# Setup order, row matmuls and weight slices of a four-stage routed transformer kernel

## The chip, the cores and the metric

The kernel runs on one core of a Trainium2 chip. The metric is the device time of one execution in microseconds (us). A profiled execution has a span, from its first to its last instruction, and a time of its own, which also holds the little that lies around the span. TensorE is called PE here, VectorE DVE, ScalarE ACT, GpSimd POOL; SP is SyncE, which issues most of the DMAs.

## What is computed

128 sequences of 64 tokens with 256 features pass four layers. Cut to what matters:

```
def reference(x, expert, time, bias, safety, cond, mask, ...):      # x: 128 x 64 x 256
    # A: routed expert (8 of them), one per sequence
    h = gelu(x @ Wi[expert] + bi[expert]);  y = layernorm(h @ Wo[expert] + bo[expert] + x) * gamma[expert] + beta[expert]
    # B: adaptive layer norm, attention with 16 heads and a bias, feed forward
    emb = silu(sin_emb(time)) @ W_ada + b_ada          # sin_emb: sine and cosine of time * 40 * freq
    z = layernorm(y) * (1 + emb[:, :256]) + emb[:, 256:]
    z = z + attention(z, bias, mask) @ Wo + bo;  z = z + ffn(layernorm(z) * g2 + beta2)
    # L2: gated low-rank response, on the output of B
    U, V = gram_schmidt(U), gram_schmidt(V);  basis = U @ V.T
    z = z + gate(mean(z), safety) * ((z @ basis) @ basis.T[:, :32] @ resp_w.T + resp_b + safety_bias)
    # C: one of three small MLPs by cond, or nothing, then a layer norm
    return layernorm(z + mlp[cond](z)) * gamma + beta
```

## The kernel before, in words

All matmuls of float32 data are made of three fp32r matmuls: both operands are split into a rounded high part (a copy into an fp32r tile) and the rest, the low part (whole minus high, the helper `low`, L1353), and high x high, high x low and low x high are added up in PSUM (`passes`, L354 to L356). Four sequences of one expert make a tile of 256 tokens; the trace has 34 such tiles in stage A.

**Setup (L395 to L468, L594 to L668, L974 to L992, L1235 to L1348, L1792 to L1794).** SP issues the loads one after the other in the order of the code: constants, indices, the columns of biases, U and V, the time steps, W_ada, b_ada, the small tensors, the bias rows (1.4 MB, spread to all partitions), three expert rows of 1 MB each, then Wi and Wo of the first expert, and, once the routing table is there (`route_ready`), the x of the first tile and the masks. DVE works through the routing twice, `which` 0 (experts) and 1 (conditions), then the transposed small weights, then, once the rows have come, the bias rows of later stages (`resp_rows`, `out_rows`), then the time embedding (L1321 to L1338, 24 operations, each with a semaphore that the next one waits for). ACT makes sine and silu of it, PE multiplies it with W_ada (L627), DVE adds b_ada (L1341) and signals `emb_done`, on which SP stores it to DRAM (L454). After that SP issues seven fills of a DRAM buffer (L460), the first piece of stage B's weights (L465), and `a_next(0)`, the x of the second tile (L420).

**Stage A.** PE: `hidden` for eight column blocks f (fc1, 48 matmuls), then `tokens_out` for eight chunks c (fc2, 48 matmuls); at c == 3 it transposes the x of the next tile (`a_turn`, L634). After f == 3 a plain float32 matmul (L677) picks one column of U and V with `sel` for one step of Gram-Schmidt. ACT: gelu of fc1 (L1006), a square with a sum (L1012), the layer norm's scaling of the tile before (L986), the high part of the next x (L992). DVE, `a_tile`: `sel`, the residual and statistics of the tile before (`finish`), high and low part of the hidden layer (`split_hidden`), the Gram-Schmidt step (`gs_dot`, `gs_step`), the low part of the next x. POOL: base of the residual, gain and offset, a piece of stage B's weights (L1782, L1784). At the start of an expert the staged weights are split: pieces 0 and 1 (Wi) by DVE alone (`a_weight`, L1422 and L1353), pieces 2 and 3 (Wo) by ACT (high, L1001) and POOL (low, L1790). PE waits for the first piece before f == 0.

**From A to B.** SP loads two raw pieces of stage C's weights (L504, 0.77 MB each), stores the last tile (L437), waits until it has landed, loads x, the embedding rows and the bias of the first step. DVE finishes Gram-Schmidt, ACT and PE make the response matrix. ACT and DVE split the three raw pieces of stage C's weights (`raw_high` L1026, `raw_low`) among the first steps of B.

**Stage B** is a pipeline of 32 steps; in step i each engine works on tiles i + 2 to i - 3 in an order written out by hand (`b_step` of each engine). **Stage C** is not touched but for its wait for the weights.

Of the kernel before, what the change touches and what calls it, by code (L numbers as in the profile page):

```python
# [17 lines left out]
I32 = mybir.dt.int32  # L18
# [68 lines left out]
RAW = WC_COLS // 3  # L87
# [36 lines left out]
def build(nc, inp, const, out):  # L124
    ctx = ExitStack()
    with ctx:
# [21 lines left out]
        warm = sb("warm", [P, 1])  # L148
# [30 lines left out]
        last_of = sb("last_of", [1, 2, A_TILES + 1], I32)  # L179
# [40 lines left out]
        rstd1 = sb("rstd1", [P, PAIRS])  # L220
        minus_half = sb("minus_half", [P, PAIRS])
# [65 lines left out]
        wrap = hflat[:, 1664:1920].rearrange("p (a n) -> p a n", a=2)  # L287
        w_ada = ada
        piece = ada[:, :, :].rearrange("p a d -> p (a d)")[:, 0:PIECE]
        b_ada = xm[:, :, :].rearrange("p a d -> p (a d)")  # L290
# [3 lines left out]
        sel = sb("sel", [2 * R, 2, R])  # L294
# [18 lines left out]
        def bank(n, shape=None, **kw):  # L313
# [3 lines left out]
        names = """const_in idx_in rows_in small_in  # L317
# [3 lines left out]
            gs_sel gs_row gs_norm2 gs_dot gs_norm gs_step gs_done  # L321
            m_ps m_sb m_hi_ready m_ready vblk_zero
            a_w_in a_w_hi a_w_lo a_x_in a_xT a_xh a_xl a_xb a_fc1 a_gelu a_hi a_split a_fc2 a_res a_stat a_var
            a_rstd a_shift a_norm a_gain a_y a_out blank_xb blank_ps raw_in raw_hi raw_lo c_filled b_w_in b_w_hi b_w_lo a_w_last a_w_mid
# [12 lines left out]
        hid_flat = hid[:, :, :].rearrange("p f t -> p (f t)")  # L337
# [4 lines left out]
        raw_cols = [slice(n * RAW, (n + 1) * RAW) for n in range(3)]  # L342
        raws = [hid_flat[:, 0:RAW], stage[:, 1, 0:RAW], hid_flat[:, 0:RAW]]
# [14 lines left out]
        def w_piece(n):  # L358
# [8 lines left out]
            return hi[v], lo[v], staged[v]  # L367

# [24 lines left out]
        def _(sp):  # L393
# [7 lines left out]
            sp.dma_start(tstep[:, :], inp["itok_B_34_63"].partition_broadcast(P)).then_inc(s["small_in"], 16)  # L401
            sp.dma_start(w_ada[:, :, :], inp["L1_cond_W_ada"].rearrange("(c p) n -> p c n", p=P)).then_inc(s["small_in"], 16)
            sp.dma_start(b_ada, inp["L1_cond_b_ada"].partition_broadcast(P)).then_inc(s["small_in"], 16)
# [7 lines left out]
            for n in range(len(EROWS)):  # L411
                sp.dma_start(erows[:, n, :, :], inp["erows_packed"][n].partition_broadcast(P)).then_inc(s["rows_in"], 16)
# [124 lines left out]
            def b_step(i):  # L537
# [7 lines left out]
                if among(i, 2):  # L545
                    b_load_ada(i + 2)
# [1415 lines left out]
```

## Time and profile before

| what | us |
|---|---|
| three runs | 1732.07, 1734.15, 1736.98 (median 1734.15) |
| the profiled execution, its own time | 1731.34 |
| its span | 1729.5 |
| PE busy in the span | 1558.5 (90%) |
| DVE, ACT, POOL busy | 1291.3, 959.0, 900.0 |

The profile has several views. The page gives busy times and the DMA issues with their sizes and time to landing. A table of windows gives the busy time of each engine in stretches of the span. The timeline lists instructions with start, duration and, in brackets, how long the engine sat idle before and what ended it. The chain of waits follows the end of the span back to what released each step.

### The profile page before, as it was taken

What the parts mean: (1) busy time and instruction counts of PE and PEld (TensorE: products, weight loads), DVE (VectorE), ACT (ScalarE), POOL (GpSimd) and SP (SyncE); (2) the same over time, 40 slices, a digit from 0 to 9 for tenths busy, and PEclk for the clock granted to TensorE, in tenths of its full rate; (3) what the DMA queues carried; (4) which work ended last, traced back from release to release, by engine and by line L of the source; (5) the groups of instructions that cost most, each with busy time, mean ns of one, the idle gap of its engine ahead of it and who ended that gap; (6) DMA issues with size and microseconds to landing.
All of it is one profiled execution on the core that took longest, in us unless ns stands there. A gap on an engine that the chain in (4) does not pass through costs nothing.

```text
span 1729.5 us, 47918 instructions
## 1 busy us (share of the span) xinstructions
PE 1558.5 (90%) x15349; PEld 1477.1 (85%) x15350; DVE 1291.3 (75%) x2747; ACT 959.0 (55%) x1780; POOL 900.0 (52%) x794
## 2 busy tenths in 40 slices
PE   2899989998994599999999999999999999688996
PEld 1889989988893499999999999999999998677895
DVE  5888888888884568787777777787878786378765
ACT  1554455455541466666666666656565666356664
POOL 0555554555553465656556565656565653055433
PEclk9999999999996799999999999999999999889998
DMA  7421221222114333343434343424243431034322
GB/s 215 131 92 44 91 92 52 92 92 88 46 46 122 79 69 69 78 73 73 74 71 77 68 82 64 89 57 91 56 90 63 86 67 20 20 101 115 93 62 65
DMA packets 235432, 136.43 MB, mean 79 GB/s; under 512 B 155760, under 2 KB 223626, under 8 KB 234890
## 3 DMA queue, kind: packets, MB, share of 16 engines
q1 hardware_dynamic: 226153, 127.14, 31.7%
q10 hardware_dynamic: 9248, 8.92, 1.8%
q8 instruction: 15, 0.25, 0.1%
q14 instruction: 16, 0.12, 0.0%
HBM read 107.16 MB, written 28.84 MB: 79 GB/s over the span
## 4 chain that ended last, share of the span: by engine, by line
PE 65%; DVE 15%; issue 9%; ACT 3%; POOL 2%; DMA 1%; ACTq 1%; DVEq 1%; SPq 1%; POOLq 0%
PE ps L354 18%; PE ps L356 16%; PE ps L355 16%; PE ps L763 5%; PE ps L634 4%; DVE ht_h L1570 3%; PE ps L737 2%; DVE hid_h L1358 2%; PE ps L751 2%; DVE hid_l L1353 2%; DVE ht_l L1353 1%; DVE stats L1366 1%; ACT ps L1153 1%; POOL rstd L1895 1%; PE ps L817 1%
## 5 line engine op out<-in xcount | busy, mean ns | idle before, releaser
L1353 DVE TENSOR_TENSOR hid_l<-hid,hid_h 128x512 fp32r<-128x512 f32 x264 | 194.0, 736 | 96.2 <-ACT hid_h L1078 90.6
L354 PE MATMUL ps<-xh,wc_hi 128*128 128x256 f32 x720 | 216.9, 301 | 37.5 <-DVE xl L1353 20.1
L356 PE MATMUL ps<-xh,wc_lo 128*128 128x256 f32 x720 | 207.8, 289 | 0.0
L355 PE MATMUL ps<-xl,wc_hi 128*128 128x256 f32 x720 | 207.6, 288 | 0.0
L354 PE MATMUL ps<-wc_hi,hid_h 128*128 128x256 f32 (+1 forms) x680 | 196.4, 289 | 6.2 <-DVE hid_l L1353 6.2
L1742 POOL TENSOR_TENSOR rstd<-vare,minus_half 128x2 f32<-128x2 f32 x99 | 72.5, 732 | 241.0 <-DVE vare L1375 241.0
L354 PEld LDWEIGHTS ps<-xh,wc_hi 128*128 128x128 f32 x720 | 141.7, 197 | 61.6 <-issue 22.1
L355 PE MATMUL ps<-wc_lo,hid_h 128*128 128x256 f32 (+1 forms) x680 | 192.3, 283 | 0.0
L356 PE MATMUL ps<-wc_hi,hid_l 128*128 128x256 f32 (+1 forms) x680 | 192.1, 283 | 0.0
L1845 POOL TENSOR_TENSOR stage<-stage,amax 128x1024 f32<-128x1024 f32 x64 | 122.3, 1910 | 115.5 <-DVE amax L1532 115.5
L1823 POOL TENSOR_TENSOR stage<-stage,maskf 128x1024 f32<-128x1024 f32 x64 | 165.2, 2599 | 3.1 <-DMA stage<-fside_Bx16xSxS 3.1
L354 PE MATMUL ps<-ht_h,wb_hi 128*128 128x256 f32 x512 | 151.2, 295 | 12.5 <-DVE ht_l L1353 12.5
L354 PE MATMUL ps<-wb_hi,hid_h 128*128 128x256 f32 x512 | 153.9, 301 | 0.0
L355 PE MATMUL ps<-ht_l,wb_hi 128*128 128x256 f32 x512 | 144.8, 283 | 0.0
L356 PE MATMUL ps<-ht_h,wb_lo 128*128 128x256 f32 x512 | 144.5, 282 | 0.0
L356 PE MATMUL ps<-wb_hi,hid_l 128*128 128x256 f32 x512 | 144.4, 282 | 0.0
L355 PE MATMUL ps<-wb_lo,hid_h 128*128 128x256 f32 x512 | 144.4, 282 | 0.0
L355 PEld LDWEIGHTS ps<-xl,wc_hi 128*128 128x128 f32 x720 | 142.1, 197 | 0.0
L356 PEld LDWEIGHTS ps<-xh,wc_lo 128*128 128x128 f32 x720 | 141.8, 197 | 0.0
L354 PEld LDWEIGHTS ps<-wc_hi,hid_h 128*128 128x128 f32 x680 | 130.1, 191 | 8.6 <-DVE hid_l L1353 8.0
L1006 ACT ACTIVATE hid<-ps,cols 128x256 f32<-128x256 f32 x272 | 110.8, 473 | 41.5 <-PE ps L356 40.9
L356 PEld LDWEIGHTS ps<-wc_hi,hid_l 128*128 128x128 f32 x680 | 130.1, 191 | 0.0
(274 smaller groups left out, 5143.1 us busy)
## 6 DMA issues: line engine op xcount, KB each, us to landing
stage<-fside_Bx16xSxS SPq DMA_DIRECT2D x128, 256.0 KB, 5.0
ada<-emb_dram SPq DMA_DIRECT2D x128, 128.0 KB, 2.8
xin<-x SPq DMA_DIRECT2D x144, 64.0 KB, 2.1
l_out<-yout SPq DMA_DIRECT2D x35, 256.0 KB, 2.3
out<-stage SPq DMA_DIRECT2D x140, 64.0 KB, 1.9
shared<-l_out ACTq DMA_DIRECT2D x34, 256.0 KB, 2.8
stage<-L_cond_Wi SPq DMA_DIRECT2D x8, 1024.0 KB, 5.0
stage<-L_cond_Wo SPq DMA_DIRECT2D x8, 1024.0 KB, 7.5
```

Of the source, the lines that this page charges most:

```text
L354: pe.matmul(o, lhs[0], rhs[0], start=first, stop=False)
L355: pe.matmul(o, lhs[0], rhs[1], start=False, stop=False)
L356: return pe.matmul(o, lhs[1], rhs[0], start=False, stop=last)
L634: last = pe.transpose(dst[:, c, p * P:(p + 1) * P], src[:, p, c * P:(c + 1) * P], ident)
L737: last = pe.matmul(scores[b2 * S:(b2 + 1) * S, r, n * S:(n + 2) * S] .rearrange("q (h k) -> q h k", h=2), qt[r * 32:(r + 1) * 32, c, t0:t0 ...
L763: last = pe.matmul(pv_ps[p][b2 * S:(b2 + 1) * S, c * 4 + r, :], prob_t[:, p * KC + c, r, b2 * S:(b2 + 1) * S], vblk[:, p, b2, c * 4 + r, : ...
L1006: last = act.activation(hid[:, f, :], ps[:, 1 + f // 2, (f % 2) * TQ:(f % 2 + 1) * TQ], ACT.Gelu, bias=cols[:, bass.ds(e * FC + f, 1)])
L1353: return dve.tensor_tensor(out_t, whole, high.bitcast(F32), ALU.subtract)
L1570: dve.tensor_copy(ht_h[:, :, :], ht[:, :, :]).then_inc(s["b_hth"], 1)
L1742: pool.tensor_tensor(to[:, :], of[:, :], minus_half[:, :], ALU.pow).then_inc(sem_rstd, 1)
L1823: pool.tensor_tensor(v, v, maskf[:, p:p + 1, :].to_broadcast([P, NH, S]), ALU.add)\
L1845: pool.tensor_tensor(v, v, amax[:, p, :].rearrange("q (h o) -> q h o", o=1).to_broadcast([P, NH, S]), ALU.subtract).then_inc(s["b_sub"], 1)
```

## The change

- **Loads.** Wi of the first expert goes ahead of the small tensors, Wo behind them; the expert rows and bias rows are loaded behind the first tile's x. The time steps have a semaphore of their own.
- **Engines in the setup.** The time embedding moves from DVE to POOL, with each two-operation step in two instructions. The copies of transposed weights and U, V out of PSUM move from DVE to ACT, and small bias operations to POOL. A gelu of one column is put ahead of stage A. The bias rows are made after stage A. The routing of conditions is multiplied on PE after the small transposes, and its last three operations are gone.
- **Stage A.** The row matmul becomes two fp32r matmuls of `sel` with high and low part of U and V, moved from f == 3 to f == 5. High parts of the hidden chunks 2 and 3 move from DVE to ACT, and so do those of the weight pieces 0 and 1, whose low parts DVE makes at the end of the expert before. Two small DVE operations of the Gram-Schmidt step become tensor_scalar.
- **A to B.** The first x is loaded half by SP and half by ACT's queue, the first embedding rows and bias by ACT's queue.
- **Stage C's weights** are loaded in 32 slices of 144 columns, one in each step of B, and split by ACT and DVE there.

```
@@ setup, SP
+            sp.dma_start(tstep[:, :], inp["itok_B_34_63"].partition_broadcast(P)).then_inc(s["time_in"], 16)
+            sp.dma_start(stage[:, 0, :].rearrange("p (k n) -> p k n", k=KC),
+                         inp["L0_cond_Wi"][0].rearrange("(k p) n -> p k n", p=P)).then_inc(s["a_w_in"], 16)
...
+            sp.dma_start(stage[:, 1, :].rearrange("p (k n) -> p k n", k=FC),
+                         inp["L0_cond_Wo"][0].rearrange("(k p) n -> p k n", p=P)).then_inc(s["a_w_in"], 16)
...
             sp.wait_ge(s["route_ready"], 1)
+            load_quad(sp, slots(sp, src_i, 0, 0, B - 1), x_rows, s["a_x_in"])
+            for n in range(len(EROWS)):
+                sp.dma_start(erows[:, n, :, :], inp["erows_packed"][n].partition_broadcast(P)).then_inc(s["rows_in"], 16)
+            sp.dma_start(rows[:, :, :], inp["rows_packed"].partition_broadcast(P)).then_inc(s["rows_in"], 16)
@@ A to B, SP
-            load_raw(1)
-            sp.wait_ge(s["a_split"], apart(sp, n_a * (FC // 2)))
-            load_raw(0)
             a_store(n_a)
+            first = slots(sp, slot_i, 0, 0, A_SLOTS - 1, 2)
             sp.wait_ge(s["a_out"], apart(sp, (n_a + 1) * 16))
+            load_quad(sp, [n + QS for n in first], l0_out, s["b_x_in"])
@@ stage B, SP, between the loads of x and of the embedding rows
+            def b_load_w(i):
+                sp.wait_ge(s["c_w_lo"], i if isinstance(i, int) else apart(sp, i))
+                sp.dma_start(wc_in[:, :], inp["wc"][:, bass.ds(i * SLICE, SLICE)]).then_inc(s["c_w_in"], 16)
@@ PE
+            route(1)
+            pe.wait_ge(s["route_ready"], 2)
             a_turn(0)
+            pe.wait_ge(s["setup_act"], 3)
+            for c in range(KC):
+                last = pe.matmul(bank(6), wrap[:, c, :], w_ada[:, c, :], start=(c == 0), stop=(c == KC - 1))
...
-                        if f == 3:
+                        if f == 5:
                             pe.wait_ge(s["gs_sel"], apart(pe, g + 1))
-                            pe.matmul(ps[0:2 * R, 6, 0:D], sel[:, :, :], uvt[:, :], start=True, stop=True)\
+                            pe.wait_ge(s["gs_low"], apart(pe, g + 1))
+                            pe.matmul(ps[0:2 * R, 6, 0:D], sel[:, :, :], uvt_h[:, :], start=True, stop=False)
+                            pe.matmul(ps[0:2 * R, 6, 0:D], sel[:, :, :], uvt_l[:, :], start=False, stop=True)\
                                 .then_inc(s["gs_row"], 1)
@@ ACT
+            act.activation(warm[:, 0:1], k("freq"), ACT.Gelu)
             a_xhi(0)
...
-                act.wait_ge(s["a_fc2"], g0)
-                for n in (2, 3):
+                for n in range(4):
+                    if n == 2:
+                        act.wait_ge(s["a_fc2"], g0)
...
+                    act.wait_ge(s["gs_step"], g + 1)
+                    act.activation(uvt_h[:, :], uvt, ACT.Copy).then_inc(s["gs_high"], 1)
...
+                        if f >= 5 and f % 2 == 1:
+                            j = f // 2
+                            act.wait_ge(s["a_gelu"], g * (FC // 2) + j + 1)
+                            act.activation(hid_h[:, 2 * j:2 * j + 2, :], hid[:, 2 * j:2 * j + 2, :], ACT.Copy)\
+                                .then_inc(s["a_hi2"], 1)
@@ ACT, after the last tile of A: embedding rows, two of the four loads of x, the bias; then
             act.wait_ge(s["m_ps"], 3)
             act.activation(m_hi[:, :, :], bank(3, "p (c n) -> p c n", c=KC), ACT.Copy).then_inc(s["m_hi_ready"], 1)
@@ ACT, stage B, ahead of b_act_ctx
+            def b_act_w(i):
+                act.wait_ge(s["c_w_in"], i * 16 + 16)
+                act.activation(wc_hi[:, bass.ds(i * SLICE, SLICE)], wc_in[:, :], ACT.Copy).then_inc(s["c_w_hi"], 1)
@@ DVE, a_tile
+                dve.wait_ge(s["gs_step"], g + 1)
                 gs_select(g)
                 finish("a", g, xb[:, :, :], 1e-12)
+                dve.wait_ge(s["gs_high"], g + 1)
+                low(uvt_l[:, :], uvt, uvt_h[:, :]).then_inc(s["gs_low"], 1)
...
+            with dve.Fori(0, E - 1) as e:
+                a_tiles(e)
+                a_weight(e + 1, 0)
+                a_weight(e + 1, 1)
+            a_tiles(E - 1)
@@ DVE, stage B, after b_ln1
+            def b_weight_low(i):
+                dve.wait_ge(s["c_w_hi"], i + 1)
+                v = bass.ds(i * SLICE, SLICE)
+                low(wc_lo[:, v], wc_in[:, :], wc_hi[:, v]).then_inc(s["c_w_lo"], 1)
@@ POOL, setup: 24 operations of this kind
+            for n, by in enumerate((-TURN1, -TURN2, -TURN3)):
+                then(pool.tensor_scalar(turned_by, turns, by, None, ALU.mult))
+                then(pool.tensor_tensor(wrap, turned_by, wrap if n else both, ALU.add))
```

## Rows read from the trace of the kernel before

**Rows 1.** Windows, two stretches: busy us of each engine, PE's granted clock, DMA

```profile
120.00:525.00 405.00, 384.66 (x2957) 361.19 (x2958) 341.12 (x719) 208.40 (x424) 223.85 (x244) 0.98 0.23 72
...
608.00:1500.00 892.00, 870.49 (x10075) 837.71 (x10073) 663.60 (x1316) 555.95 (x963) 499.54 (x360) 1.00 0.36 69
```

**Rows 2.** Chain of waits, setup: start us, us, what

```profile
10.05 13.39 DMA shared<-erows_packed
```

**Rows 3.** Timeline of SP, setup: start us, us, line, operation, count

```profile
24.27 7.70 SPq L449 DMA_DIRECT2D mask<-mask_Bx1xSxS_bk  x2
41.89 0.37 SPq L454 DMA_DIRECT2D emb_dram<-ht  x1
...
54.66 2.79 SPq L420 DMA_DIRECT2D xin<-x  x4
```

**Rows 4.** Timeline of PE, first tile: first matmul, transposes of the second x

```profile
46.21 0.58 PE L354 MATMUL ps<-xh,wc_hi 128*128 128x256 f32 x1 [4.97 <-DVE wc_lo L1353]
...
59.08 0.66 PE L634 MATMUL ps<-cst,xin 128*128 128x128 f32 x4
```

**Rows 5.** Page, DMA issues: KB each, median us from issue to landing

```profile
xin<-x SPq DMA_DIRECT2D x144, 64.0 KB, 2.1
l_out<-yout SPq DMA_DIRECT2D x35, 256.0 KB, 2.3
```

**Rows 6.** Timeline of POOL: a two-input operation of 128 columns

```profile
547.64 0.40 POOL L1815 TENSOR_TENSOR maskf<-maskf,masked 128x128 f32<-128x128 f32 x1
```

**Rows 7.** Timeline of PE, third tile: its start and its row matmul

```profile
76.05 0.38 PE L354 MATMUL ps<-xh,wc_hi 128*128 128x256 f32 x1
76.27 0.28 PE L355 MATMUL ps<-xl,wc_hi 128*128 128x256 f32 x1
...
78.78 0.28 PE L355 MATMUL ps<-xl,wc_hi 128*128 128x256 f32 x1
78.90 0.28 PE L356 MATMUL ps<-xh,wc_lo 128*128 128x256 f32 x1
79.11 0.64 PE L677 MATMUL ps<-xm,sel 64*64 64x256 f32 x2
...
79.91 0.28 PE L355 MATMUL ps<-xl,wc_hi 128*128 128x256 f32 x1
```

**Rows 8.** Timeline of PE, first tile of the second expert

```profile
103.69 0.39 PE L354 MATMUL ps<-xh,wc_hi 128*128 128x256 f32 x1 [1.75 <-DVE wc_lo L1353]
...
107.93 0.61 PE L677 MATMUL ps<-xm,sel 64*64 64x256 f32 x2 [1.10 <-DVE sel L1397]
...
112.39 0.39 PE L354 MATMUL ps<-wc_hi,hid_h 128*128 128x256 f32 x1 [0.79 <-DVE hid_l L1353]
```

**Rows 9.** Timeline of DVE, then POOL, same tile; one `sel` of a later tile

```profile
105.96 1.82 DVE L1397 COPY sel<-cst 64x64 f32 x1 [0.47 <-issue]
...
119.71 0.18 DVE L1397 COPY sel<-cst 64x64 f32 x1
...
104.51 5.55 POOL L1790 TENSOR_TENSOR wc_lo<-stage,wc_hi 128x1024 fp32r<-128x1024 f32 x2 [2.75 <-ACT wc_hi L1001]
```

**Rows 10.** Chain of waits, from A to B: start us, us, what

```profile
534.06 6.32 DMA l_out<-yout
...
548.55 1.27 POOL xm L1829
...
567.39 1.23 DVE stage L1527
```

**Rows 11.** Timelines of PE and DVE: first scores; last raw piece

```profile
562.58 1.43 PE L737 MATMUL ps<-shared 32*64 32x128 f32 x64 [1.68 <-ACT shared L1036]
...
594.18 1.75 DVE L1353 TENSOR_TENSOR wc_lo<-hid,wc_hi 128x1536 fp32r<-128x1536 f32 x1
```

**Rows 12.** Timelines of ACT and DVE, one step in mid B

```profile
1014.46 0.60 ACT L1059 ACTIVATE ctx_h<-ps 128x512 fp32r<-128x512 f32 x1 [1.40 <-PE ps L634]
...
1007.14 0.69 DVE L1353 TENSOR_TENSOR hid_l<-hid,hid_h 128x512 fp32r<-128x512 f32 x1 [2.70 <-ACT hid_h L1078]
```

More of the change, by code:

```diff
@@ L293, in build @@
         uvt = xm[0:2 * R, 0, :]
-        sel = sb("sel", [2 * R, 2, R])
+        sel = sb("sel", [2 * R, 2, R], F32R)
+        uvt_h = sb("uvt_h", [2 * R, D], F32R)
+        uvt_l = sb("uvt_l", [2 * R, D], F32R)
         junk = xm[0:2 * R, 1, :]
@@ L526, in b_load_ada @@
                     sp.wait_ge(s["b_xm"], i)
[L527 to L531 removed]
+                load_ada(sp, i)
             def b_store(i, dst):
@@ L599, in _, with route @@
             pe.transpose(ps[:, 7, 0:COLS_W], cols_in[:, :], ident[0:COLS_W, 0:COLS_W]).then_inc(s["setup_ps"], 1)
-            for which in range(2):
+            def route(which):
                 pe.wait_ge(s["routed"], 2 * which + 1)
@@ L621, in _ @@
                 last = pe.transpose(ps[0:2 * R, 4, c * P:(c + 1) * P], uv[:, c, :], ident)
-            last.then_inc(s["setup_ps"], 1)
-            pe.wait_ge(s["setup_act"], 2)
-            for c in range(KC):
-                last = pe.matmul(bank(6), wrap[:, c, :], w_ada[:, c, :], start=(c == 0), stop=(c == KC - 1))
             last.then_inc(s["setup_ps"], 1)
@@ L903, in _ @@
             pe.wait_ge(s["resp_ready"], 3)
-            for i in range(-1, 3):
+            b_step(-1)
+            pe.wait_ge(s["m_ready"], 1)
+            for i in range(0, 3):
                 b_step(i)
@@ L1131, in b_step @@
                     b_act_high(i - 1, 3)
-            b_step(-1)
-            raw_high(0)
-            raw_high(1)
-            b_step(0)
-            raw_high(2)
-            for i in range(1, 3):
+            for i in range(-1, 3):
                 b_step(i)
@@ new lines, in _ @@
+            for by in (-64.0, -32.0, -4.0):
+                then(pool.tensor_scalar(tp, tq, by, None, ALU.mult))
+                then(pool.tensor_tensor(tr, tp, tf if by == -64.0 else tr, ALU.add))
+            then(pool.tensor_scalar(tp, tr, 0.01, None, ALU.mult))
+            then(pool.tensor_tensor(tq, tp, tq, ALU.add))
+            then(pool.tensor_scalar(tq, tq, 4000.0, None, ALU.mult))
+            then(pool.tensor_scalar(ang, tq, k("freq"), None, ALU.mult))
+            both = ang.rearrange("p (o n) -> p o n", o=1).to_broadcast([P, 2, P])
@@ L1793, in _ @@
+            then(pool.tensor_scalar(wrap[:, 1, :], wrap[:, 1, :], 2 * np.pi * 0.25, None, ALU.add))
+            pool.tensor_scalar(wrap, wrap, HALF_TURN, -HALF_TURN, ALU.min, ALU.max).then_inc(s["wrap_ready"], 1)
             pool.wait_ge(s["turned"], 4)
             pool.memset(xb[:, :, :], 0.0).then_inc(s["blank_xb"], 1)
+            a, z = COLS["L1_cond_bq"]
+            then(pool.tensor_scalar(bq[:, :], cols[:, a:z], HD ** -0.5, None, ALU.mult))
+            for c in range(KC):
+                then(pool.tensor_scalar(bk_head[:, c, :], k("head"), col("L1_cond_bk", c), None, ALU.mult))
@@ L1795, in _ @@
+            then(pool.tensor_scalar(gb2[:, :], gb2[:, :], -1.0, None, ALU.mult))
+            pool.wait_ge(s["setup_act"], 1)
+            for b2 in range(2):
+                then(pool.tensor_scalar(modden[b2 * S:(b2 + 1) * S, :],
+                                        safety[b2 * S:(b2 + 1) * S, :].rearrange("p (n b) -> p n b", b=2)[:, :, b2],
+                                        1.0, None, ALU.add))
+            pool.sem_inc(s["blank_xb"], 1)
             pool.wait_ge(s["route_ready"], 3)
```

317 lines of the change are left out of this document (147 added, 170 removed).

## The prediction

> **What bounds the kernel now.** I read the windows first, then the chain of waits of the setup and of the passage from A to B, then the timelines of single tiles and steps. In the stretch of stage A PE is busy 384.66 of 405 us, in stage B 870.49 of 892 us [rows 1]. Both are PE's, so an edit on another engine pays there only where PE stands idle: the setup, the starts of experts, the passage from A to B. The chain of the setup begins with 13.39 us for the expert rows [rows 2], which lie ahead of the first weights and x in the queue though nothing needs them yet. PE's first matmul of stage A starts at 46.21 [rows 4]. The first tile can't hand over before the x of the second one has come. SP loads that from 54.66 to 57.45 [rows 3]; the last of its four loads begins about 0.5 before that end and lands 2.1 later [rows 5], at 59.1, and PE's transposes start at 59.08 [rows 4]. So already today SP's list sets the end of the first tile.
>
> **The setup: minus 9.9 us.** By engines alone much more would go: the expert rows leave the path, and the embedding leaves DVE. But what counts is when SP reaches `a_next(0)`. On its list stand the masks (24.27 to 31.97), then the store of the embedding (41.89, held up by `emb_done`), the fills, the first weight piece, and the x at 54.66 [rows 3]. The list behind the embedding takes 54.66 - 41.89 = 12.8 us and is not touched. In front of it, all bytes that were loaded before the masks are still loaded before them, so I take the masks to keep SP until 32.0 as today. Is `emb_done` there by then? POOL makes the embedding in 24 operations; a two-input operation of 128 columns takes 0.40 [rows 6], those of 256 columns about twice that as an estimate, so with 0.2 for each handshake about 15 to 18 us from the landing of the time steps at about 5, while DVE routes. Sine, silu, PE's product and DVE's sum then take about 8, which gives 28 to 31. So the store moves from 41.89 to 32.0: 9.9 us, and the second tile starts as much earlier. Bounds: 14 us if the masks don't hold SP and `emb_done` (28) decides; 3 us if masks behind 4.4 MB of rows hold it seven us longer. I take 9.9, the row that stands. The copies on ACT and the small operations on POOL cost nothing: both engines wait there for the embedding anyway; without that cover they cost some 2 us together.
>
> **Stage A's row matmul: minus 9.9 us.** From the last matmul of f == 3 to the second one of f == 4 it takes 79.91 - 78.90 = 1.01 us, where two steps of 0.12 (78.78 to 78.90) would be 0.24 [rows 7]: the plain float32 matmul costs PE 0.77. The two fp32r matmuls have as many columns as the others, so 0.24 is the lower bound, 0.77 (no gain) the upper. I take 0.24 for them and 0.24 for the restart after a wait, as at the tile's start (76.05 to 76.27, 0.10 over a step, and as much ahead of it): 0.48, the nearest row of its kind. That saves 0.29 for each of 34 tiles (one store each, and a closing one [rows 5]): 9.9 us, between 0 and 18. ACT takes over two copies and the copy of U and V in each tile; behind them its scaling comes about 0.6 later, POOL and SP's load of x for the next tile but one too. I cost that at nothing, as ACT is busy 208.40 of 405 us [rows 1], but the cover is thin: the load of x has about 1 us left as an estimate from the same sums as above, and the shorter tile takes 0.3 of it.
>
> **Starts of experts: nothing.** At the second expert PE waits 1.75 for the low part of the first piece, 1.10 for `sel`, 0.79 for the split of the hidden layer [rows 8]. The first shrinks, since ACT makes the high parts ahead of DVE; but DVE can start only after ACT's copy, and ACT has two more to make. The second becomes a wait for `gs_low`, which stands on DVE behind `sel`, residual and statistics. POOL's two splits last from 104.51 to 110.06, and `sel` takes 1.82 beside them, 0.18 without [rows 9]. So `gs_low` comes at about 111, when PE, started at 103.7 or earlier, has been done with f == 5 since 108. What the first wait gives the second takes; I cost the seven starts at zero, between 12 us of gain (1.75 each) and 15 of loss (2 each).
>
> **From A to B: minus 10.5 us.** The last store takes 6.32 to land while two raw weight pieces are loaded [rows 10]; a tile's store mostly takes 2.3 [rows 5]. Without the pieces that is 4.0 us. Two queues share the loads of x; four took 2.79 [rows 3], so half of it, 1.4, goes. POOL's modulation (548.55 [rows 10]) comes 5.4 earlier, unless DVE, where the low part of the response matrix now stands ahead of the first normalisation, waits for ACT's high part behind the bias loads: then up to 2 us less. The first scores end at 562.58 + 1.43 = 564.01 [rows 11], and DVE adds the bias at 567.39 [rows 10], after two raw splits: 3.4 us. The third split takes 1.75 [rows 11] in the next step. Sum 5.4 + 3.4 + 1.75 = 10.5, between 6 and 13. Bias rows on DVE after A lie beside PE's response matrix.
>
> **Stage B's slices: nothing.** Each step gets one load on SP ahead of the embedding rows, one copy of 144 columns on ACT ahead of `ctx_h`, one subtraction on DVE ahead of the first hidden split. ACT stands idle 1.40 before `ctx_h` for PE; DVE 2.70 before that split for ACT [rows 12]. Operations of 512 columns take 0.60 and 0.69 there, so a slice fits. Behind SP's new wait stand only rows that the next step needs. Without the cover the copy costs at most 0.6 a step, 19 us for 32.
>
> **Sum.** 9.9 + 9.9 + 0 + 10.5 + 0 = 30.3. The profiled execution took 1731.34 (span 1729.5), 2.8 below the median of 1734.15. 1734.15 - 30.3 = 1704.
>
> **Rivals.** *POOL beside DVE in the setup.* For it: `sel` took ten times as long beside POOL [rows 9]. The routing has some 25 small operations on DVE; if each waits 0.40 for one of POOL's, the first x, the rows and masks behind it and so SP's list come up to 10 us later and the setup gains nothing: 1714. Against it: not every operation meets one. The Trainium skill, GPSIMD Engine Reference, Key points, says that GpSimd shares its SBUF interfaces with VectorE, in contention with instructions of a two-port mode or with two SBUF inputs. By that rule this rival would hold, and the trace agrees as far as `sel` goes. I give it 0.17.
>
> *Starts of experts get dearer.* The wait for `gs_low` holds PE 2 us longer at each of eight starts, as POOL's next operation also falls on DVE's low part: 15 us, 1719. For it: the order on DVE; against: the splits start earlier too. 0.18.
>
> *More goes than I sum.* The wait of 1.75 vanishes at seven starts (12), and SP is bound by `emb_done` (4): 1688. 0.15.
>
> *Slower: slices on ACT's queue.* If the slice lands after ACT has reached it, `ctx_h`, and with it PE's next transposes, wait in each of 32 steps. From 30.3 / 32 = 0.95 us per step this eats all; at 2 us it gives 1768. For it: ACT's queue is in order and PE has no idle time in B. Against: SP can load a slice once DVE has split the one before, right after the normalisation, and loads of x land 2.1 after issue [rows 5], well ahead of `ctx_h`. 0.05.
>
> **How the numbers follow.** The forecast has 0.45. The range, 1686 to 1722, goes from the rival with more gain to a little past dear expert starts; it leaves out the slower one and combinations at both ends. About 0.3% (5 us) is what a measurement of this kernel can tell from no change. Faster by more than that is all but the slower rival and half a dozen in a hundred where two losses meet: 0.91; within it 0.05; slower 0.04.
>
> **What would show it.** Right: the embedding's store near 32, the second x loaded near 45, the row matmul's stretch 0.5 in place of 1.01, the first modulation 5 us and the first addition of bias 9 us earlier against the end of A, PE as busy in B as now. Wrong: the masks holding SP well past 32; PE idle over 3 us for `gs_low`; PE waiting for x in common tiles of A; ACT idle on a slice.

## The result and the profile after

The changed kernel takes 1706.51 us (median of four runs, 1701.41 to 1708.45), the kernel before 1733.11 on the same chip: a ratio of 0.984, with a 95% interval of 0.981 to 0.987. That is 26.6 us less, where 30.3 were forecast. The profiled execution took 1708.45 (span 1706.6), 1.9 above its median; that of before lies 1.8 below its own, so the two traces differ by only 22.9. Where these went, by the same marks in both:

| mark in the trace | before | after | earlier by |
|---|---|---|---|
| PE's first matmul of stage A | 46.21 | 31.64 | 14.57 |
| first matmul of the second tile | 63.11 | 57.36 | 5.75 |
| last store in A's loop (SP) | 525.88 | 517.49 | 8.39 |
| first modulation of B (POOL) | 548.55 | 534.17 | 14.38 |
| first addition of bias (DVE) | 567.39 | 549.03 | 18.36 |
| last modulation of B | 1428.82 | 1407.82 | 21.00 |
| first copy of stage C (POOL) | 1514.77 | 1492.81 | 21.96 |
| end of the span | 1729.5 | 1706.6 | 22.9 |

So the setup gave 5.75 (9.9 forecast), stage A 2.64 (9.9), the passage to the first addition of bias 9.97 (8.8), and all behind it 4.5 (1.75). The windows that answer to [rows 1]:

```profile
120.00:520.00 400.00, 370.05 (x2919) 358.47 (x2917) 282.48 (x675) 218.04 (x483) 222.90 (x245) 0.97 0.22 71
...
608.00:1480.00 872.00, 849.72 (x9828) 816.96 (x9827) 658.55 (x1319) 553.15 (x975) 489.35 (x353) 1.00 0.39 72
```

In B PE is as busy as before, 97.4% of the stretch for 97.6%. In A it is less busy than before, 92.5% for 95.0%, though DVE's busy share fell from 84 to 71%: PE waits more there than it did.

**Setup.** The chain of waits of the changed kernel (start, us, what), where [rows 2] showed the expert rows:

```profile
2.71 6.23 DMA hid<-itok_B
9.10 0.30 POOL hid L1797
...
24.81 0.41 POOL hid L1815
25.24 0.42 ACT hid L989
...
33.36 1.79 DVE ht L1439
35.17 1.48 SPq L468
...
50.55 2.08 DMA xin<-x
52.67 1.11 PE ps L627 x4
```

The expert rows are gone from it. The time steps land only at 8.9, POOL works until 25.2, and DVE ends the embedding at 35.15. Only then does SP's list go on, and the second x comes at 52.6. PE, which had started 14.57 us earlier, waits 5.38 for it. Its transposes come 6.41 earlier than before (52.67 for 59.08 in [rows 4]), the second tile 5.75: from 52.67 to 56.07 PE's granted clock is 0.57, where it was 1.00 before.

**Stage A.** From one copy of the next x's high part to the next, a common tile takes 12.51 us in place of 12.93. The seven first tiles of later experts take 17.19 to 19.97, on average 18.98; before they took 17.28, and the tile behind each 13.67 in place of 12.93. So an expert's start cost 5.09 over common tiles (17.28 + 13.67 - 2 x 12.93) and now costs 6.47 (18.98 - 12.51). Over 33 intervals: 33 x 0.42 = 13.9 gained, 7 x 1.38 = 9.7 lost again. Of the 4.2 left, 3.0 show from the second of these copies to the last (459.70 for 462.72); a few single tiles took up to 0.9 more than the common one. PE's timeline at the second expert (brackets: idle before, and what ended it), against [rows 8], and a common row matmul, against [rows 7]:

```profile
96.71 0.39 PE L356 MATMUL ps<-xh,wc_hi 128*128 128x256 f32 x1 [1.64 <-DVE wc_lo L1340]
...
104.04 0.44 PE L679 MATMUL ps<-uvt_h,sel 64*64 64x256 f32 x1 [2.76 <-DVE uvt_l L1340]
...
156.53 0.28 PE L358 MATMUL ps<-xh,wc_lo 128*128 128x256 f32 x1
156.74 0.33 PE L679 MATMUL ps<-uvt_h,sel 64*64 64x256 f32 x1
156.91 0.28 PE L680 MATMUL ps<-uvt_l,sel 64*64 64x256 f32 x1
157.12 0.38 PE L356 MATMUL ps<-xh,wc_hi 128*128 128x256 f32 x1
157.34 0.28 PE L357 MATMUL ps<-xl,wc_hi 128*128 128x256 f32 x1
```

The row matmul's stretch is 0.81 (157.34 - 156.53) in place of 1.01: 0.20 of the 0.42. At the start the wait for the first weight piece hardly shrank, and the one for the low part of U and V is 2.76 (2.74 to 2.76 at all seven, 3.80 in the very first tile). What it does to PE's clock stands in the windows of that start (last columns: granted clock, DMA share, GB/s):

```profile
99.00:101.30 2.30, 2.28 (x20) 2.08 (x18) 2.27 (x4) 1.23 (x4) 2.30 (x2) 1.00 0.00 0
101.30:104.00 2.70, 0.00 (x0) 0.00 (x0) 2.56 (x7) 0.84 (x2) 2.70 (x3) 0.89 0.00 0
104.00:105.50 1.50, 1.46 (x6) 1.17 (x7) 1.43 (x4) 0.77 (x3) 1.15 (x3) 0.50 0.18 39
...
108.50:110.00 1.50, 1.50 (x9) 1.50 (x9) 0.75 (x2) 1.47 (x4) 0.00 (x0) 0.50 0.89 309
...
470.20:475.00 4.80, 4.80 (x40) 4.61 (x41) 3.87 (x11) 3.45 (x8) 1.49 (x4) 1.00 0.17 55
```

PE stood idle for the whole of the second stretch, and from 104 to 110 the granted clock is 0.50, which is 1.2 GHz in place of 2.4. Behind the same wait the clock fell at six of the seven starts. The last one (the window from 470.20) kept 1.00 and took 17.19, the others 18.58 to 19.97: the lower clock costs 1.4 to 2.8 us a start. In four variants that leave this part alone (second x ahead of the fills, two-input forms back, fills in B, masks late) six starts without a fall took 17.18 to 17.20. Why a start is spared, no run shows.

This is the whole loss at the starts. Without it a start costs 17.19 - 12.51 = 4.68, less than the 5.09 before. In length the waits only moved: 1.64 + 2.76 = 4.40 now, and 1.75 + 1.10 + 0.79 with the 0.74 of the tile behind, 4.38, before. The kernel before had falls too, at four of its seven starts, behind the 1.75 for the first weight piece:

```profile
174.00:177.00 3.00, 3.00 (x16) 3.00 (x16) 2.54 (x2) 1.86 (x3) 2.75 (x1) 0.50 0.02 5
```

They cost nothing there: with a fall a first tile took 17.25 to 17.33, without one 17.23 to 17.27. PE, slower by then, waited neither for `sel` (1.10 at the other starts) nor long for the hidden layer (0.43 for 0.79).

**From A to B**, the chain of waits, against [rows 10]:

```profile
524.70 2.21 DMA l_out<-yout
...
534.17 1.27 POOL xm L1867
...
549.03 1.24 DVE stage L1524
```

The store lands in 2.21 in place of 6.32. No weight split stands ahead of the first addition of bias.

### The profile page after: what moved, and what is told of

It reads as the page before. It is cut to its first block, busy times and chain, and to the rows that moved or that the text cites. A ratio compares the mean times of both kernels' runs of the same rounds, so it can differ in the third digit from the quotient of the medians.

```text
span 1706.6 us, 48158 instructions
## 1 busy us (share of the span) xinstructions
PE 1548.4 (91%) x15349; PEld 1480.0 (87%) x15350; DVE 1217.4 (71%) x2689; ACT 977.6 (57%) x1891; POOL 911.8 (53%) x824
## 4 chain that ended last, share of the span: by engine, by line
PE 71%; DVE 9%; issue 6%; ACT 4%; POOL 3%; ACTq 2%; SPq 2%; DMA 2%; DVEq 1%; POOLq 0%
PE ps L356 20%; PE ps L358 18%; PE ps L357 18%; PE ps L766 5%; PE ps L627 4%; DVE ht_h L1567 3%; PE ps L740 2%; PE ps L754 2%; DVE ht_l L1340 1%; DVE stats L1353 1%; ACT ps L1180 1%; PE ps L820 1%; POOL rstd L1933 1%; ACTq L1191 1%; PE ps L813 1%
## 5 line engine op out<-in xcount | busy, mean ns | idle before, releaser
L1340 DVE TENSOR_TENSOR hid_l<-hid,hid_h 128x512 fp32r<-128x512 f32 x264 | 186.9, 711 | 149.4 <-ACT hid_h L1109 81.2
L1737 POOL TENSOR_TENSOR rstd<-vare,minus_half 128x2 f32<-128x2 f32 x99 | 82.3, 831 | 233.3 <-DVE vare L1362 233.3
L357 PE MATMUL ps<-wc_lo,hid_h 128*128 128x256 f32 (+1 forms) x680 | 196.0, 288 | 0.0
L358 PE MATMUL ps<-wc_hi,hid_l 128*128 128x256 f32 (+1 forms) x680 | 195.6, 288 | 0.0
L356 PEld LDWEIGHTS ps<-wc_hi,hid_h 128*128 128x128 f32 x680 | 134.7, 198 | 2.3 <-DVE hid_l L1340 2.3
L357 PEld LDWEIGHTS ps<-wc_lo,hid_h 128*128 128x128 f32 x680 | 134.6, 198 | 0.0
```

The source lines that it names most:

```text
L356: pe.matmul(o, lhs[0], rhs[0], start=first, stop=False)
L357: pe.matmul(o, lhs[0], rhs[1], start=False, stop=False)
L358: return pe.matmul(o, lhs[1], rhs[0], start=False, stop=last)
L1340: return dve.tensor_tensor(out_t, whole, high.bitcast(F32), ALU.subtract)
L1737: pool.tensor_tensor(to[:, :], of[:, :], minus_half[:, :], ALU.pow).then_inc(sem_rstd, 1)
```

## Experiments

Ratios, with their 95% intervals, are to the kernel before on the same chip. Its median was 1733.11 to 1735.06 in the four sets of runs, so medians of two rows compare to about 2 us.

| run | median us | ratio to before |
|---|---|---|
| the change | 1706.51 | 0.984 (0.981 to 0.987) |
| low part of U and V first | 1695.93 | 0.977 (0.975 to 0.980) |
| second x ahead of the fills | 1707.00 | 0.984 (0.982 to 0.986) |
| two-input forms back | 1706.63 | 0.985 (0.983 to 0.986) |
| plain row matmul | 1697.48 | 0.979 (0.977 to 0.981) |
| before, warm gelu alone | 1743.82 | 1.005 (1.004 to 1.007) |
| before, two small operations alone | 1720.06 | 0.993 (0.991 to 0.995) |
| row parts a tile earlier | 1696.91 | 0.979 (0.977 to 0.980) |
| fills in B | 1703.43 | 0.981 (0.978 to 0.983) |
| both of these | 1684.07 | 0.972 (0.970 to 0.973) |
| masks late | 1710.53 | 0.987 (0.985 to 0.989) |
| slices twice | 1704.48 | 0.984 (0.982 to 0.986) |
| before, raw pieces later | 1733.59 | 1.000 (1.000 to 1.001) |

How exact a profile is for one cause: from the last modulation of B to the first copy of C it took 85.0 us in five traces of the changed kernel and its variants, 87.1 to 87.3 in four and 88.0 in one, at mean granted clocks of 0.92 in the five and 0.88 to 0.91 in the others, with nothing changed there. What happens in A is therefore read from A.

### What the starts of experts lose

```
                 gs_select(g)
+                dve.wait_ge(s["gs_high"], g + 1)
+                low(uvt_l[:, :], uvt, uvt_h[:, :]).then_inc(s["gs_low"], 1)
                 finish("a", g, xb[:, :, :], 1e-12)
-                dve.wait_ge(s["gs_high"], g + 1)
-                low(uvt_l[:, :], uvt, uvt_h[:, :]).then_inc(s["gs_low"], 1)
```

> The changed kernel, with the low part of U and V made ahead of the residual and the statistics in each tile. Theory (the order on DVE makes the low part late): PE's wait ahead of the row matmul, 3.80 us in the first tile and 2.76 at each of the seven later starts, falls below 0.5, the wait for the first weight piece stays at 1.64, and the time falls by 17 to 23 us against the changed kernel, to about 1686. Rival (the wait only moves on, since residual, statistics and the split of the hidden layer then come up to 1.5 later): PE waits about 2 us for the hidden layer's low part at each start, and the time falls by less than 7 us.

Measured: 10.6 us less, between the two. The wait at the row matmul fell to 1.53 at five of the seven starts, not below 0.5, since beside POOL's weight split `sel` takes 1.5 and the low part 2.6 us. At the other two the low part took 0.41, between POOL's two operations, and PE did not wait for it. Up to 1.71 came back as a wait for the hidden layer. PE's granted clock still fell at three of the seven starts, to 0.52 on average from 104.5 to 107.0 at the second expert, whose first tile took 19.67 for the 17.55 to 17.57 of two starts with like waits and no fall. Order was the cause, but this order is not early enough.

The other way, without any low part:

```
-    pe.matmul(ps[0:2 * R, 6, 0:D], sel[:, :, :], uvt_h[:, :], start=True, stop=False)
-    pe.matmul(ps[0:2 * R, 6, 0:D], sel[:, :, :], uvt_l[:, :], start=False, stop=True)
+    pe.matmul(ps[0:2 * R, 6, 0:D], sel[:, :, :], uvt, start=True, stop=True)
```

> The changed kernel, with the row matmul as a plain float32 one again, still behind f == 5, and without the high and the low part of U and V. Theory (two fp32r matmuls save 0.20 a tile, and their low part costs 2.76 at each start): the stretch of the row matmul is 1.01 in place of 0.81, the period 12.71 in place of 12.51, which is 7 us in all; the waits for the low part go, 23 us; the time falls by 13 to 19 us. Rival one (the two matmuls save the whole 0.42): the period is 12.93 and the time falls by less than 10. Rival two (at a start PE waits for sel instead, 1.10 as before the change): it falls by 5 to 8.

Measured: the stretch 1.01 and the period 12.71, as the theory has it, against rival one; a first tile takes 16.45 to 16.51, with no wait at the row matmul, against rival two. The time fell by 9.0, less than forecast, since PE now waits 1.22 for the hidden layer at each start, and 8.37 in place of 5.38 for the second x. The new row matmul saves 33 x 0.20 = 6.6 us, and at the starts, where the excess over a common tile is 16.47 - 12.71 = 3.76 without it and 6.47 with it, it costs 7 x 2.71 = 19.0: as ordered in the change it is a loss.

Last, the parts made early enough, on ACT and DVE at the end of the tile before:

```
                     a_xhi(g + 1)
+                    act.wait_ge(s["gs_step"], g + 2)
+                    act.activation(uvt_h[:, :], uvt, ACT.Copy).then_inc(s["gs_high"], 1)
...
+            def gs_row_parts(g):
+                gs_select(g)
+                dve.wait_ge(s["gs_high"], g + 1)
+                low(uvt_l[:, :], uvt, uvt_h[:, :]).then_inc(s["gs_low"], 1)
...
                 a_xlo(g + 1)
+                gs_row_parts(g + 1)
```

> The changed kernel, with sel, the high and the low part of U and V made at the end of the tile before, ahead of the weight copies of ACT and the weight split of POOL. Theory (the wait for the low part, and the half clock that PE has for 6 us behind it, are what the starts lost): no wait at the row matmul; the first weight piece 1.64 to 2.1 as ACT copies it 0.4 later; the hidden layer's low part 1.0 to 1.3; the granted clock stays 1.00 through the starts; an expert's first tile takes 16.3 to 16.7 in place of 18.98 on average, and the time is 16 to 20 us under the changed kernel's, about 1688. Rival (POOL's weight split beside DVE makes the hidden layer's split late whatever the order): waits of 2 or more for it, first tiles over 17.3 as with the low part first, about 1695.

Measured: first tiles 16.49 to 16.65, with no wait at the row matmul. In A, from the second high part of x to the last, it takes 443.34 in place of 459.70: 16.4 us, what the theory asked for. One part of the theory failed: the granted clock fell to 0.50 at four of the seven starts, behind the wait for the first weight piece. It cost nothing: those four took 16.53 to 16.59, the others 16.49 to 16.65, where PE waited 1.43 to 1.45 for the hidden layer instead. What went is the long wait and the price of the lower clock behind it, not the lower clock. The medians differ by 9.6 only, the two traces by 13.5: the second x, which this edit does not touch, now holds PE 6.71 in place of 5.38, and B's end took 2.3 longer in this trace; the rest is not explained by it.

### The second x

```
-            for q in [n - 1 for n in ends] + [ends[-1] + j for j in range(3)]:
...
             sp.wait_ge(s["route_ready"], 3)
             piece_in(0)
             a_next(0)
+            for q in [n - 1 for n in ends] + [ends[-1] + j for j in range(3)]:
...
```

> The changed kernel, with the first weight piece and the x of the second tile loaded ahead of the seven fills. Theory (SP's list alone holds the second x): the load starts near 40 us in place of 48.47, once POOL has read the first x at 39.5; PE's wait of 5.38 goes, the second tile starts at 52 in place of 57.36, and the time falls by 5 to 6 us. Rival (the transfers of rows and masks are what makes it late, or the fills now hold the second expert's weights): the x still lands after 47, or PE waits over 2 us more at the second expert; 0 to 3 us.

Measured: no change. The second tile's x was copied at 46.88 in place of 53.82, as the theory has it, and then the third x was late. SP and PE, timelines:

```profile
39.70 3.59 SPq L378 DMA_DIRECT2D xin<-x  x4
45.74 4.28 SPq L497 DMA_DIRECT2D l_out<-cst  x7
...
58.95 2.48 SPq L378 DMA_DIRECT2D xin<-x  x4
...
63.14 0.33 PE L627 MATMUL ps<-cst,xin 128*128 128x128 f32 x1 [4.22 <-DMA xin<-x]
```

What the fills no longer cost the second tile they cost the third. So they were taken out of the setup:

```
             b_step(-1)
             b_step(0)
+            for q in [n - 1 for n in ends] + [ends[-1] + j for j in range(3)]:
...
```

> The changed kernel, with the seven fills issued in stage B behind its second step, in place of the setup. Theory (with the fills behind the second x, SP still loaded the third x late, so the 6.9 us that the second tile gained went again): the second tile starts 6 to 7 us earlier, the third x keeps no one waiting, and the time falls by 6 to 8 us to about 1699. Rival (SP's list in B has no room for 5 us of fills): PE idle over 2 us in one step of B, and less than 3 us of gain.

In A the theory holds: the second x is copied at 47.44, the next interval is 12.50 in place of 13.37, and A ends 7.4 earlier. PE in B stays as busy, against the rival. The total fell by 3.1, with intervals that overlap; alone the gain is not shown. With the row parts a tile earlier as well, the edits of both runs together:

> The changed kernel with both: row parts made at the end of the tile before, and the fills in B. Theory (two separate losses): the sum of the two, 22 to 28 us under the changed kernel, and up to 3 more from the first tile, where PE no longer waits 3.80 for the low part: 1677 to 1684. Rival (the second x is late for another reason once the first tile is shorter: POOL reads the first x only at 39.5): PE waits 2 to 4 us for the second x, 1684 to 1688.

Measured: 22.4 us under the change, ratio 0.972 to before, the fastest of all, and more than the 9.6 and 3.1 of the two alone. PE's wait for the second x is 0.34 (6.71 with the row parts alone), so the rival falls; and B's end took 85.0 in this trace, 87.2 and 87.3 in the traces of the two alone, which is no merit of the edits. PE at the second expert, the windows around it, and one at the fourth expert:

```profile
88.44 0.39 PE L357 MATMUL ps<-xh,wc_hi 128*128 128x256 f32 x1 [1.78 <-DVE wc_lo L1342]
...
96.45 0.39 PE L357 MATMUL ps<-wc_hi,hid_h 128*128 128x256 f32 x1 [1.44 <-DVE hid_l L1342]
...
92.40:96.40 4.00, 2.61 (x20) 2.08 (x18) 3.93 (x7) 3.11 (x9) 3.92 (x4) 1.00 0.00 0
96.40:99.40 3.00, 2.95 (x24) 2.94 (x24) 2.90 (x9) 1.35 (x3) 2.10 (x3) 1.00 0.31 87
...
210.00:213.00 3.00, 3.00 (x16) 3.00 (x16) 2.05 (x6) 1.71 (x3) 2.92 (x2) 0.50 0.22 75
```

PE still waits 1.78 and 1.44, 3.2 in all, but never 2.7 at once, and the clock stays at 1.00 here and at five other starts. At the fourth expert it fell behind the first wait, and the second one did not come. First tiles take 16.57 to 16.71, the one with the fall 16.61.

What holds SP ahead of the embedding's store?

```
-                sp.dma_start(mask8[b2 * S:(b2 + 1) * S, :, :],
...
             a_next(0)
+                sp.dma_start(mask8[b2 * S:(b2 + 1) * S, :, :],
```

> The changed kernel, with the masks loaded behind the x of the second tile. Theory (the end of the embedding on DVE holds SP, not the masks): the store of the embedding stays at 35 us, the second x near 48, PE's wait for it at 5 to 6, the time within 3 us of the changed kernel's. Rival (the masks hold SP, or their transfers hold the rows and with them POOL and DVE): the store goes below 33 and the time falls by over 4 us.

The store stayed at 35.27 and the second x at 47.83: it is the embedding. The masks then held up the third x, for which PE waited 3.44 us. The median is 4.0 above the change's, with intervals that overlap.

### Who shortened the common tile

The row matmul explains 0.20 of 0.42. The first idea was the two small operations, undone:

```
-    dve.tensor_scalar(gs[:, 4:5], gs[:, 3:4], gs[:, 3:4], None, ALU.mult)
+    dve.tensor_tensor(gs[:, 4:5], gs[:, 3:4], gs[:, 3:4], ALU.mult)
-    dve.tensor_scalar(gs[:, 6:7], k("later")[0:2 * R, bass.ds(i, 1)], gs[:, 1:2], gs[:, 5:6],
-                      ALU.mult, ALU.mult)
+    dve.scalar_tensor_tensor(gs[:, 6:7], gs[:, 1:2], gs[:, 5:6], k("later")[0:2 * R, bass.ds(i, 1)],
+                             ALU.mult, ALU.mult)
```

> The changed kernel, with the two small operations of the Gram-Schmidt step back in their old forms (tensor_tensor and scalar_tensor_tensor on 64 x 1). Theory (they held DVE, so that the low part of the next x came just as PE wanted it): each takes over 1 us again in place of 0.20 and 0.27, the period of a common tile rises from 12.51 to 12.7 or more, the tile behind an expert's start by 0.5 besides, and the time rises by 7 to 12 us. Rival (the whole 0.42 of the shorter period is the row matmul's): the period stays 12.51, and the time changes by less than 2 us.

A miss: the period stayed 12.51. One of the two took 1.18 again, the other 0.15, and the low part of x still ended ahead of PE's need. So in the changed kernel something else covers them; which part of the change, no run shows. The second idea was the table load of 1.28 us that ACT had in each tile, and that the gelu ahead of A removes:

```
+            act.activation(warm[:, 0:1], k("freq"), ACT.Gelu)
             a_xhi(0)
```

> The kernel before, with nothing but the gelu of one column ahead of stage A. Theory (in each tile ACT loads its table for 1.28 us ahead of the first gelu, DVE's chain starts that much later and ends with the low part of the next x just as PE wants it): the 34 loads of 1.28 are gone, a common tile takes 12.70 in place of 12.93, the tile behind an expert's first one 12.9 in place of 13.67, and the time falls by 8 to 13 us. Rival (the load lies beside other work; the high copies that moved to ACT shortened the tile): the period stays 12.93 and the time changes by less than 2 us.

A miss on both sides: the loads are gone, these 34 and eight more ahead of ACT's weight copies, the period stays 12.92, and the time rises by 8.8 us, at the starts: 19.4 in place of 17.28, less what the tile behind gains (12.92 in place of 13.67). DVE, POOL and PE at the second expert:

```profile
104.73 2.90 DVE L1423 CAST wc_hi<-stage 128x1024 fp32r<-128x1024 f32 x1
107.66 3.25 DVE L1354 TENSOR_TENSOR wc_lo<-stage,wc_hi 128x1024 fp32r<-128x1024 f32 x1
...
104.43 2.64 POOL L1791 TENSOR_TENSOR wc_lo<-stage,wc_hi 128x1024 fp32r<-128x1024 f32 x1 [1.49 <-ACT wc_hi L1002]
...
111.16 0.51 PE L677 MATMUL ps<-xm,sel 64*64 64x256 f32 x1 [3.16 <-DVE sel L1398]
```

Without the load POOL's split starts earlier against DVE's second weight piece, whose two operations last 2.90 and 3.25 beside it (0.68 and 1.23 for the first piece); then `sel` is late. In the kernel before, the table load ahead of ACT's weight copies had kept the two apart: ACT's first copy stands 4.2 us behind its copy of x there, 2.9 in this run. That is read from the timelines; no run tests it alone.

If undoing a part of the change shows nothing because others cover it, that part alone, put into the kernel before, may. DVE and POOL in a common tile of that kernel:

```profile
154.80 1.19 DVE L1409 TENSOR_TENSOR gs<-gs 64x1 f32<-64x1 f32 x1
...
156.33 1.14 DVE L1414 SCALAR_TENSOR_TENSOR gs<-gs,cst 64x1 f32<-64x1 f32 x1
...
154.70 1.28 POOL L1752 TENSOR_TENSOR yout<-yout,shared 128x512 f32<-128x512 f32 x1 [3.04 <-ACT yout L986]
156.16 1.29 POOL L1756 TENSOR_TENSOR yout<-yout,shared 128x512 f32<-128x512 f32 x1 [0.18 <-POOL yout L1752]
```

> The kernel before, with nothing but the two small operations of the Gram-Schmidt step as tensor_scalar. Theory (what DVE does behind the last gelu, up to the low part of the next x, ends just as PE wants it; the two operations are 1.19 and 1.14 of that): they take 0.2 to 0.3 each, the low part of x comes 1.8 earlier, a common tile takes 12.70 in place of 12.93, the tile behind an expert's first one 12.7 to 12.9 in place of 13.67, the time falls by 8 to 13 us. Rival (PE's restart at a tile's start has another cause): the period stays at 12.92 as without the table loads, and the time changes by less than 3 us.

The theory holds for the common tile: the period is 12.71, and the time 13.2 us less (ratio 0.993), half of what the whole change gives, from two lines. The 0.22 a tile make 7.3 of it; the rest falls at the starts, where first tiles take 16.53 to 16.72 in place of 17.28 and the tile behind 12.71 at four, as the theory has it, but 13.40 to 13.52 at three. DVE, timeline of this run:

```profile
153.02 0.21 DVE L1409 TENSOR_SCALAR gs<-gs 64x1 f32<-64x1 f32 x1
...
153.57 0.27 DVE L1414 TENSOR_SCALAR gs<-cst,gs 64x1 f32 x1 [0.15 <-DVE gs L1411]
...
154.76 0.69 DVE L1353 TENSOR_TENSOR xl<-ps,xh 128x512 fp32r<-128x512 f32 x1 [0.41 <-ACT xh L992]
...
157.09 0.69 DVE L1390 TENSOR_TENSOR res<-ps,xb 128x512 f32<-128x512 f32 x1 [1.37 <-PE ps L356]
```

DVE now waits for ACT ahead of the low part of x, and for PE behind it. Before, that low part ended at the moment when PE wanted it, which showed at PE only as a restart of 0.23.

### Slices and raw pieces

```
+                act.activation(wc_lo[:, bass.ds(i * SLICE, SLICE)], wc_in[:, :], ACT.Copy).then_inc(s["c_w_hi"], 1)
                 act.activation(wc_hi[:, bass.ds(i * SLICE, SLICE)], wc_in[:, :], ACT.Copy).then_inc(s["c_w_hi"], 1)
...
+                low(wc_lo[:, v], wc_in[:, :], wc_hi[:, v]).then_inc(s["c_w_again"], 1)
+                dve.wait_ge(s["c_w_again"], i + 1)
                 low(wc_lo[:, v], wc_in[:, :], wc_hi[:, v]).then_inc(s["c_w_lo"], 1)
```

> The changed kernel, with each slice of stage C's weights copied twice by ACT and subtracted twice by DVE. Theory (the slices lie in idle time of both engines): the step of B stays at 28.27 to 28.3, the time within 3 us. Rival (there is no room left, and what is copied costs its length): 0.3 to 0.6 a step, 10 to 19 us more.

The step stays at 28.26 to 28.27 and the time within 2.0 us. A copy takes 0.31 on ACT and a subtraction 0.30 on DVE; where there are two subtractions a step they take 0.83 each on average, and it all still fits. The passage from A to B was tried in the kernel before:

```
-            load_raw(1)
-            load_raw(0)
             a_store(n_a)
...
             b_load_x(0, first)
             b_load_ada(0)
+            load_raw(1)
+            load_raw(0)
```

> The kernel before, with the first two raw pieces of stage C's weights loaded behind the first x and embedding rows of stage B. Theory (the raw pieces make the last store land late): the store lands in 2.2 to 2.6 us in place of 6.32, the first modulation comes 4 to 5 us earlier against the end of A; the raw splits still stand ahead of the first addition of bias, which comes 0 to 4 us earlier; the time falls by 0 to 4. Rival (the store takes 6 us for another reason, such as what else moves at the end of A): it still lands in over 5 us.

The store is out at 534.37, and the x behind it is issued from 537.77, so it landed within 3.4 us in place of 6.32: the raw pieces did hold it. But against the last store in A's loop the first modulation came 21.85 behind (548.94 - 527.09) in place of 22.67, 0.8 earlier for the 4 to 5 of the theory: DVE is at the response matrix and a fill with zeros until 545.8, so that the x waits for it. In the change this list is earlier too, since POOL takes the last norm of Gram-Schmidt ahead of its two operations on yout (`gs_last`); DVE waits 1.35 us for it, where it waited 5.41. No run has that part alone. And SP's timeline shows what the pieces hold up next:

```profile
534.37 0.41 SPq L437 DMA_DIRECT2D l_out<-yout  x1
537.77 2.52 SPq L420 DMA_DIRECT2D xin<-l_out  x4
...
543.58 0.37 SPq L504 DMA_DIRECT2D hid<-wc  x1
543.99 9.58 SPq L495 DMA_DIRECT2D stage<-fside_Bx16xSxS  x4
```

The bias loads behind them take 9.58 us to issue, and DVE waits 6.00 for the x of the next step. In either order the pieces cost about the same; the change gains by having neither there.

## Why the prediction was right, point by point

The time lay in the range, 2.5 us above the forecast. Of the steps the passage to B and the slices held. The setup fell short by 4.2, the row matmul by 3.2, and the starts lost 9.7: 17 us together. Gains that were not in the sum, 7.3 at the heads of tiles, 1.2 in the passage and 2.8 behind it, gave back 11. The medians are 3.7 further apart than the two traces. So the mechanisms held in part, and that the total came this near is luck: errors of both signs that nearly cancelled.

- **Setup, 9.9: measured 5.75.** The step that failed is the time of `emb_done`, "28 to 31", and with it "I take the masks to keep SP until 32.0". The masks let SP go at 33.1, near enough, but the embedding ended at 35.15: the time steps landed at 8.9 instead of 5, and what follows POOL took 9.9 instead of 8, as DVE adds b_ada only behind the two weight splits and its second addition took 1.79 beside POOL. So the store moved by 6.7. The list behind it, untouched as forecast, took 13.3 for 12.8, and PE's lower clock behind its wait a net 0.66. The bound that PE gains nothing from its earlier start beyond this list held.
- **Row matmul, 9.9: 6.6 to 6.8.** The term was over-sized: 0.57 over two plain steps, where 0.48 was taken. (The sign "0.5 in place of 1.01" was a slip; the working gave 0.72 for the stretch, and 0.81 came.)
- **Not in the sum: the other 0.22 of the tile's 0.42.** The two small operations were listed in the change and priced nowhere. Alone in the kernel before they give 0.22 a tile and 13.2 us in all; in the change other parts would have given the 0.22 too, as undoing them showed nothing. The prediction had the row for it in hand: [rows 7] show a step of 0.22 at a tile's start, where a plain one is 0.12, and it took that for a restart.
- **Starts of experts, nothing: 9.7 lost.** `gs_low` did come 3 us behind PE, as worked out. "What the first wait gives the second takes" was wrong in its terms: the first wait gave 0.11 (1.75 to 1.64), the second took 2.76 for 1.10, and what balanced it was the wait for the hidden layer and the late tile behind, both gone (4.40 for 4.38 in all). The step that failed is to take a wait's length for its price: the clock halved behind it at six of seven starts, and the one start where it did not cost 4.68, for 5.09 before.
- **A to B, 10.5: 9.97 to the first addition of bias**, for 5.4 + 3.4 forecast: 5.99 and 3.98. The landing gave 4.1 (4.0), and the statistics came 3.7 behind it in place of 4.8, 1.1 for the two queues (1.4); and with no raw pieces ahead of it the store left 0.97 sooner behind the one before (7.21 for 8.18), which was not priced. The sum was right with a condition that the working left out: in the kernel before the landing alone gives 0.8, as DVE's list holds the x. In the change that list is earlier by POOL's norm, which was not priced; that the norm is enough for it is argued, not shown. The low part of the response matrix held the normalisation for under 0.7, within the 2 allowed. The third raw split is within the 2.64 that B gained behind this; B's step fell by 0.03 besides.
- **Slices, nothing:** held. B's 32 steps show no wait for them, and doubled they cost nothing.
- **The rivals.** *POOL beside DVE in the setup* did not delay the first x (15.36 for 15.39). *Dear starts* was true, at 9.7 for 15, and so was its mechanism: the low part on DVE took 1.49 (102.40 to 103.89) beside POOL's next operation (102.35 to 103.61), for 0.41 in a common tile. But PE waited 1.7 longer, not 2, at seven starts, and the loss was the clock's. *More goes* had SP rightly bound by `emb_done`, but at 35.15 instead of 28, and its 1.75 shrank by 0.11 alone. *Slices late* fell. So a rival that was given 0.18 came true in substance, and the forecast stood because of gains that it had not priced.

On the contention itself: the two small operations lasted until POOL's multiplication or addition ended (154.80 + 1.19 for 154.70 + 1.28), and as tensor_scalar 0.21 and 0.27 beside the same work. The Trainium skill, SBUF — State Buffer, SBUF: two separate sides, says that of a VectorE operation with two SBUF inputs and a GpSimd operation that reads SBUF the one that starts first holds the shared pair for its whole length, and the other waits. The traces agree for these two. The Trainium skill, SBUF — State Buffer, Who interferes with whom, counts copies and casts among the operations that can take the pair, and the cast of 2.90 and the `sel` of 1.82 in [rows 9] agree with it. The prediction read the rule for the routing, where it changed nothing, and not for the tile's chain, where alone in the kernel before it was worth 13 us.

## What to carry to other kernels

A restart of 0.2 us at the head of every tile can be a chain on another engine that ends just in time: follow that engine back, and look for tiny two-input operations that last as long as POOL's. When a part is moved into an engine's in-order list, put it ahead of the work that another engine will stretch; here the same row matmul was a loss in one place and a gain in another. A wait of PE can cost more than its length: a lower clock behind it adds to the time where nothing behind has slack (1.4 to 2.8 us a start here), and nothing where PE would have waited again anyway. Undoing a part of a change says little where other parts cover it: try the part alone.

## What the runs showed of the hardware that was not expected

- Behind one idle stretch of 2.75 us PE ran at a granted clock of 0.50 at six of seven starts, for up to 6 us. Behind one of 1.75 it did so too: at four of seven starts in the kernel before and with the row parts earlier, at one of seven with both edits. Behind the 2.75 this lengthened the start by 1.4 us or more, behind the 1.75 not at all; with the low part first, a fall behind waits of 1.53 and 0.87 cost 2.1 (19.67 for 17.55). Behind the 5.38 for the second x it was 0.57 from 52.67 to 56.07.
- A 64 x 1 operation of two inputs on DVE took 0.15 or 1.19, by whether POOL was at work beside it; a 128 x 1024 cast 0.68 or 2.90.
- Removing 42 table loads of 1.28 us from ACT's work in stage A made the kernel before slower, by 8.8 us.
- In the embedding of the change a tensor_scalar of one operation took POOL 0.53 us at 128 columns (L1802) and 0.86 at 256 (L1809), one of two operations 0.30 (L1808) and 0.40 (L1815).
